# Attention pass of a four-layer graph network: the transposed one-hot rows of the score expansion are made on ScalarE instead of VectorE

## The chip, the cores and the metric

The kernel runs on one core of a Trainium2 chip. The metric is the time of one execution on the device in microseconds (us). The engines are named as in the profile: PE (TensorE), ACT (ScalarE), DVE (VectorE), POOL (GpSimd) and SP (SyncE, which here only issues DMAs). Each engine runs its own instructions in order and waits for the others by semaphores.

## What is computed

Four graph layers follow one another, each added to its input and normalised. The graph has 6250 nodes and 206250 edges, sorted by destination. The change touches only the first layer, a graph attention:

```
x_proj = (x @ W_gat.T).reshape(N, H, C)          # H = 4 heads, C = 32
a_src = einsum('nhc,hc->nh', x_proj, att_src)
a_dst = einsum('nhc,hc->nh', x_proj, att_dst)
e = leaky_relu(a_src[src] + a_dst[dst], 0.2)
alpha = exp(e - segment_max(e, dst)[dst]);  alpha /= segment_sum(alpha, dst)[dst] + 1e-16
agg = segment_sum(alpha * x_proj[src], dst)
x = layernorm(x + elu(agg + bias + x @ W_skip.T))
```

The second and third layers (sums over neighbours, done with a stored matrix of edge counts), and the fourth (an edge network with edge features) are left as they are.

## The kernel before

The attention pass walks over the edges in 1664 steps of 128 edges. Four steps are a batch (416 batches), eight batches a chunk (52 chunks). `run_batches` (L430) writes the same software pipeline out on every engine: a list of stages, each a lag and a function. In slot q of the loop an engine calls each stage's function for batch q minus its lag, in the order of the list; the loop body has 16 slots, two chunks. The order of the lists is thus the order of the instructions on each engine, and nothing reorders them.

The stages in question, by engine:

- POOL (`gat_rows`, L763 and on) issues one indirect DMA per step (L774), which gathers 128 rows of 132 numbers from `tab_proj` into a ring of 64 steps (16 batches). Before batch q it waits for `s_gseg`, the segment sums of batch q - 16, which PE makes in slot q - 3.
- SP (L645): for every eighth batch the masks of a chunk (`chunk_masks`, L632 and on: L639, two of L641, L642), for every second batch the places of the edges, copied to all 128 partitions (`gat_places`, L629, 256 KB, into `gplaces`), and two slots late the store of the edge counts (`store_columns`, L622), which waits for ACT's three copies of that batch (`s_acp`).
- DVE: one-hot matrices for the edge counts (`window_onehot`, L1615), the segment maximum of a chunk as a chain of small operations in the chunk's first four slots (`maximum_hop`, L1697 to L1778), the multiplied messages (L1649), their one-hots (L1631), the additions to the sums (L1674), and `onehot_rows` (L1623): a comparison of `gplaces` with the partition's number that gives the transposed one-hots `ghotT` of a batch, 128 x 512 in bf16.
- PE: `expand_scores` (lag 1, L959) multiplies `ghotT` by the destinations' scores; `count_edges` (lag 1, L946) counts the edges; `message_sums` (lag 13, L992) sums the messages; `turn_chunk` (lag 8, L969 to L981) turns a chunk's scores for the segment maximum.
- ACT: `chunk_scores` (lag 8: in a chunk's first slot the scores of its 32 steps are copied out of the gathered rows, L1246, which waits for all of these gathers; two Exp later, L1251 and L1254), and `copy_columns` (lag 1): the two count banks of a batch to fp8 (L1228, L1236), the expanded scores (L1231), and after each bank a relu that sums what lies beyond the exact range (L1218).

Below, the slot in which the scores of a chunk are copied is called slot 0 of the chunk; slots 1 to 7 follow. In slot 0, DVE's first scan (L1697) and all that stands behind it on PE and DVE wait for the copy of the scores.

`work` and `X` in the rows below are two large tiles of SBUF that hold most of these buffers in turn: `gplaces` and `ghotT` lie in `X`, the gathered rows and the scores in `work`.

Of the kernel before, what the change touches and what calls it, by code (L numbers as in the profile page):

```python
# [5 lines left out]
ALU = mybir.AluOpType  # L6
ACT = mybir.ActivationFunctionType
# [14 lines left out]
BATCH = 4  # L22
# [20 lines left out]
def gnn(nc, A, out):  # L43
# [49 lines left out]
    with ExitStack() as ctx:  # L93
        def sb(name, shape, dt=F32):
            return ctx.enter_context(nc.sbuf_tensor(name, shape, dt))

        def sem(name):
            return ctx.enter_context(nc.semaphore(name))
# [94 lines left out]
        gplaces = hop.take(2 * ROWS * P, BF16).rearrange("p (b j e) -> p b j e", b=2, j=ROWS)  # L193
        ghotT = hop.take(2 * BATCH * P, BF16).rearrange("p (q j e) -> p q j e", q=2, j=BATCH)
# [35 lines left out]
        sidx = sb("sidx", [P, 5, CH])  # L230
# [94 lines left out]
        s_amm = sem("adjacency_counts_added")  # L325
# [19 lines left out]
        fall = Pass("fallback")  # L345
        s_gidx = sem("gat_indices_ready")
        s_ghotT = sem("gat_onehotT_ready")
        s_gplaces = [sem(f"gat_place_rows_landed{i}") for i in range(2)]
        s_mask = [sem(f"chunk_masks_landed{i}") for i in range(2)]
        s_half = sem("expanded_parts_added")  # L350
# [75 lines left out]
        def early_batch(i, q, n):  # L426

            return isinstance(i, int) and i == 0 and q < n

        def run_batches(eng, stages, loads=None, in_body=IN_BODY):  # L430

            most, bodies = max(lag for lag, _ in stages), STEPS // (BATCH * in_body)

            def body(i, peeled):
                for q in range(in_body):
                    if loads and q % 4 == 0:
                        loads(i, q // 4)
                    for lag, fn in stages:
                        if q >= lag:
                            fn(i, q - lag)  # L440
                        elif not peeled:
                            fn(i - 1, q - lag + in_body)
            body(0, True)
            with eng.Fori(1, bodies) as i:
                body(i, False)
            for q in range(most):
                if loads and q % 4 == 0:
                    loads(bodies, q // 4)
                for lag, fn in stages:
                    if q < lag:  # L450
                        fn(bodies - 1, q - lag + in_body)
# [414 lines left out]
        def message_bank(j):  # L866

            return PS[:, 6 + j // 2, (j % 2) * AW:(j % 2 + 1) * AW]
# [313 lines left out]
        def _(act):  # L1182
            requests = [0]

            def serve(out_, in_, func, scale=1.0):

                requests[0] += 1
                act.wait_ge(s_areq, requests[0])
                nc.scalar.activation(out_, in_, func, scale=scale).then_inc(s_arep, 1)
# [27 lines left out]
            def beyond_exact(k, counts):  # L1217
                nc.scalar.activation(counts, counts, ACT.Relu, bias=limit, accum_out=excess[:, k:k + 1]).then_inc(s_excess, 1)  # L1218

            def copy_columns(i, q):  # L1220
# [15 lines left out]
                nc.scalar.copy(astage[:, 2 * (q % 4) + 1, :], PS[:, 3 + q % 2 * 2, 0:AC], saturate=False).then_inc(s_acp, 1)  # L1236
                beyond_exact(2 * q + 1, PS[:, 3 + q % 2 * 2, 0:AC])

            def chunk_scores(i, q):
                c, half, x = 2 * i + q // CHUNK, q // CHUNK, q % CHUNK  # L1240
                if x == 0:
                    for k in range(CHUNK):
                        act.wait_ge(s_got[half * CHUNK + k], 64 * i + 64)
                    if not early_batch(i, q, CHUNK):
                        act.wait_ge(s_turn, 4 * c)
                    nc.scalar.copy(scores_in.rearrange("p (t h) -> p t h", h=H), rows_in[:, half * UNROLL:(half + 1) * UNROLL, P:P + H]).then_inc(s_scores, 1)  # L1246
                elif x == 2:
                    act.wait_ge(s_hop, c * HOPS + 22)
                    if not early_batch(i, q, CHUNK):
                        act.wait_ge(s_rescale, 3 * c)  # L1250
                    nc.scalar.activation(factor, factor_z[:, 2, 0, :], ACT.Exp).then_inc(s_factor, 1)  # L1251
                elif x == 3:
                    act.wait_ge(s_hop, (c + 1) * HOPS)
                    nc.scalar.activation(rows_in[:, half * UNROLL:(half + 1) * UNROLL, P:P + H], zl[:, 0], ACT.Exp).then_inc(s_p, 1)  # L1254
            run_batches(act, ((8, chunk_scores), (1, copy_columns)), None, 16)
            serve(selfs[:, 3], selfs[:, 3], ACT.Exp)
            serve(TC, TC, ACT.Exp)
            norm()
# [131 lines left out]
        def _(dve):  # L1390
            v = nc.vector
# [218 lines left out]
            def window_onehot(rows_of, cols, values):  # L1610
                def fn(i, q):
                    if not early_batch(i, q, 2):
                        dve.wait_ge(s_amm, 2 * (i * 16 + q) - 2)
                    at = bass.ds((i * 16 + q) * WINDOWS, WINDOWS)
                    v.tensor_tensor(rows_of[:, q % 2], iota_lo[:, 0:cols, :], across(values[:, at], cols), ALU.is_equal).then_inc(s_ahot, 1)  # L1615
                return fn

            def onehot_rows(i, q):
                n, b = i * 16 + q, q // 2 % 2
                dve.wait_ge(s_gplaces[b], i * 64 + 16 * (q // 4 + 1))  # L1620
                if not early_batch(i, q, 2):
                    dve.wait_ge(s_amm, 2 * n - 3)
                v.tensor_scalar(ghotT[:, q % 2].rearrange("p j e -> p (j e)"),  # L1623
                                gplaces[:, b, (q % 2) * BATCH:(q % 2 + 1) * BATCH, :].rearrange("p j e -> p (j e)"),
                                sidx[:, 0, 0:1], None, ALU.is_equal).then_inc(s_ghotT, 1)

            def message_onehot(i, q):
                if not early_batch(i, q, 2):
                    dve.wait_ge(s_gseg, 2 * (i * 16 + q - 1))
                at = i * 2 * UNROLL + q * BATCH  # L1630
                v.tensor_tensor(D[:, q % 2 * BATCH:(q % 2 + 1) * BATCH, :], across(bank_iota, BATCH), free(dloc[:, bass.ds(at, BATCH)], P),  # L1631
                                ALU.is_equal).then_inc(s_D, 1)
# [31 lines left out]
            def add_message_sums(j):  # L1664
                def fn(i, q):
                    n = i * 16 + q
                    if q % CHUNK == 0 and j == 0:
                        dve.wait_ge(s_rescale, 3 * (2 * i + q // CHUNK) + 3)
                    if j % 2 == 0:
                        dve.wait_ge(s_gseg, 2 * n + 1 + j // 2)  # L1670
                    if not (j == 0 and early_batch(i, q, 1)):
                        dve.wait_ge(s_gadd, BATCH * n + j)
                    a = ACC[:, bass.ds(group(q * BATCH + j), 1), :].rearrange("p a c -> p (a c)")
                    v.tensor_tensor(a, a, message_bank(j), ALU.add).then_inc(s_gadd, 1)  # L1674
                return fn
# [105 lines left out]
            def keep_excess(i, q):  # L1781
                if q % 4 == 3:
                    m = i * 4 + q // 4
                    dve.wait_ge(s_excess, 8 * m + 8)
                    if not (q == 3 and early_batch(i, q, 4)):
# [3 lines left out]
            run_batches(dve, ((14, rescale), (14, add_message_sums(0)), (8, maximum_hop(0)), (0, window_onehot(LO, P, win_lo)),  # L1789
                              (14, add_message_sums(1)), (8, maximum_hop(1)), (12, messages), (8, maximum_hop(2)),  # L1790
                              (14, add_message_sums(2)), (0, window_onehot(KEY, KEYS, win_key)), (8, maximum_hop(3)),
                              (14, add_message_sums(3)), (0, onehot_rows), (8, maximum_hop(4)),
                              (12, message_onehot), (4, next_indices), (4, keep_excess)), loads, 16)
            release(dve, regs)
            dve.free_register(chunk_group)
# [205 lines left out]
            def add_step(j):  # L2001
                def fn(i, q):
# [3 lines left out]
                    if not (j == 0 and early_batch(i, q, 1)):  # L2006
                        dve.wait_ge(s_add, BATCH * n + j)
                    a = ACC[:, bass.ds(group(q * BATCH + j), 1), 0:P].rearrange("p a c -> p (a c)")
                    v.tensor_tensor(a, a, PS[:, 4 + q % 2, j * P:(j + 1) * P], ALU.add).then_inc(s_add, 1)  # L2009
                return fn  # L2010
            run_batches(dve, ((4, add_step(0)), (0, onehot_rows), (4, add_step(1)), (1, preactivation), (4, add_step(2)),
                              (4, add_step(3))), loads)
            dve.wait_ge(s_add, STEPS)
# [105 lines left out]
```

## Time and profile before

| | |
|---|---|
| time, median of 3 runs | 5750.98 us (5749.8 to 5753.75) |
| the profiled execution | 5749.51 us, span of its instructions 5747.6 us |
| busy over the span | PE 4323.5 us (75%), DVE 3291.0 (57%), ACT 2345.6 (41%), POOL 3346.6 (58%) |
| attention pass, 300 to 2400 us: busy of 2100 | PE 1683.2, DVE 1718.7, POOL 1597.4, ACT 912.9 |
| granted TensorE clock in that stretch | 0.51 of full speed |

The attention pass takes from about 158 us (the first gather) to 2423 us (the last addition of its sums). A row of a timeline or of a group gives a start or a busy time, the line of the kernel, what is written and read, and in square brackets or behind the bar the time for which the engine stood idle before it and what ended most of that. What a DMA's issue takes on its queue is not how long its data take to land.

### The profile page before, as it was taken

The numbers are of one execution on the slowest core, as the hardware profiler recorded it, in microseconds if no ns is written. First come the engines' busy times: TensorE is split into PE (matmuls) and PEld (weight loads), VectorE is DVE, ScalarE is ACT, GpSimd is POOL, SyncE is SP. The second block draws the span as 40 slices with busy tenths as digits, with TensorE's granted clock in tenths as the row PEclk, the third lists the DMA queues.
The fourth block names the chain that finished last, engine by engine and source line by source line (L and its number), as shares of the span: only waits on it lengthen the run. The fifth ranks groups of instructions, "written<-read, shape, count | busy, mean of one in ns | idle before, by whom it ended". The sixth has DMA issues, their size and how long they took to land.

```text
span 5747.6 us, 131299 instructions
## 1 busy us (share of the span) xinstructions
PE 4323.5 (75%) x30266; PEld 3605.1 (63%) x30267; DVE 3291.0 (57%) x10211; ACT 2345.6 (41%) x6652; POOL 3346.6 (58%) x3402
## 2 busy tenths in 40 slices
PE   3578878878778888629999996777777777777763
PEld 2466666666666666518888995566566566665652
DVE  6778888888888888872222344443443444444446
ACT  2344444444444444202220014555555555555543
POOL 4677777777777777300000007777777777777730
PEclk9555555555555555569999997888888888888886
DMA  4344444444444344302226654444444444444420
GB/s 116 89 99 96 99 96 98 99 96 98 98 96 99 95 99 99 89 18 84 84 74 213 196 160 108 107 104 105 105 104 107 104 104 107 104 106 105 104 50 23
DMA packets 532711, 579.76 MB, mean 101 GB/s; under 512 B 314446, under 2 KB 402934, under 8 KB 532455
## 3 DMA queue, kind: packets, MB, share of 16 engines
q1 hardware_dynamic: 423945, 351.49, 21.9%
q0 software_dynamic: 108512, 225.86, 17.2%
q14 instruction: 213, 1.74, 0.1%
q8 instruction: 41, 0.67, 0.0%
HBM read 522.03 MB, written 54.92 MB: 100 GB/s over the span
## 4 chain that ended last, share of the span: by engine, by line
POOL 31%; PE 31%; issue 18%; DVE 10%; DMA 3%; DVEq 3%; ACT 2%; POOLq 1%; SPq 0%; ACTq 0%
POOL work L794 27%; PE PS L1011 12%; PE PS L992 8%; POOL work L774 4%; PE PS L946 4%; DMA work<-tab_proj,idx 2%; DVE ACC L1674 2%; DVE region L1615 1%; PE PS L977 1%; PE PS L1164 1%; DVEq L839 1%; POOL work L739 1%; PE PS L959 1%; PE PS L1065 1%; ACT X L1236 0%
## 5 line engine op out<-in xcount | busy, mean ns | idle before, releaser
L794 POOL DMA_INDIRECT work<-tab_ps,idx x1664 | 1577.3, 948 | 1585.1 <-DMA tab_ps<-region 1078.1
L774 POOL DMA_INDIRECT work<-tab_proj,idx x1664 | 1704.5, 1024 | 525.7 <-issue 489.4
L992 PE MATMUL PS<-work,X 128*128 128x138 f32 x3328 | 1003.3, 456 | 265.9 <-DVE ACC L1674 260.3
L992 PEld LDWEIGHTS PS<-work,X 128*128 128x128 f32 x3328 | 797.8, 323 | 452.1 <-DVE ACC L1674 230.2
L1134 PE MATMUL PS<-work,region 128*128 128x128 f32 x3328 | 590.5, 332 | 421.5 <-DVE ACC L2009 348.5
L1998 DVE TENSOR_TENSOR PS<-work,PS 128x512 f32<-128x512 f32 x416 | 289.0, 695 | 973.6 <-DMA work<-tab_ps,idx 939.2
L1134 PEld LDWEIGHTS PS<-work,region 128*128 128x128 f32 x3328 | 510.7, 234 | 461.9 <-DVE ACC L2009 440.9
L946 PE MATMUL PS<-region 128*128 128x98 bf16 x3328 | 742.8, 358 | 3.1
L1011 PE MATMUL PS<-region,work 128*128 128x384 bf16 (+1 forms) x4802 | 561.3, 279 | 132.6 <-DVEq L1862 129.1
L1332 ACT ACTIVATE work<-PS 128x512 f32<-128x512 f32 x416 | 248.4, 597 | 967.7 <-DVE PS L1998 962.5
L2009 DVE TENSOR_TENSOR ACC<-ACC,PS 128x128 f32 x1664 | 470.0, 282 | 263.9 <-DVE ACC L2009 107.3
L1011 PEld LDWEIGHTS PS<-region,work 128*128 128x128 fp8e4 x4802 | 509.8, 158 | 173.9 <-issue 134.5
L1674 DVE TENSOR_TENSOR ACC<-ACC,PS 128x138 f32 x1664 | 480.0, 288 | 178.2 <-issue 113.8
L1341 ACT ACTIVATE work<-iota,dloc 128x128 bf16<-128x128 f32 x1664 | 526.2, 390 | 0.0
L1615 DVE TENSOR_TENSOR region<-region 128x1024 bf16<-128x1024 bf16 x832 | 514.5, 619 | 7.6 <-PE PS L946 2.3
L946 PEld LDWEIGHTS PS<-region 128*128 128x128 bf16 x3328 | 464.4, 153 | 72.8
L1122 PE MATMUL PS<-region 128*128 x4992 | 486.7, 245 | 0.1
L1218 ACT ACTIVATE PS<-PS,limit 128x392 f32<-128x392 f32 x832 | 483.3, 581 | 0.0
L1117 PE MATMUL PS<-wts,region 64*128 64x128 f32 x3328 | 382.7, 361 | 113.3 <-ACT region L1325 108.2
L1122 PEld LDWEIGHTS PS<-region 128*128 128x128 bf16 x4992 | 379.9, 109 | 101.5 <-issue 36.1
L1117 PEld LDWEIGHTS PS<-wts,region 64*128 64x128 f32 x3328 | 288.3, 240 | 218.0 <-ACT region L1325 179.4
L1228 ACT CAST X<-PS 128x392 fp8e4<-128x392 f32 x416 | 201.3, 484 | 419.3 <-PE PS L946 411.6
(365 smaller groups left out, 5328.3 us busy)
## 6 DMA issues: line engine op xcount, KB each, us to landing
work<-adj SPq DMA_DIRECT2D x147, 784.0 KB, 4.2
X<-place_rows SPq DMA_DIRECT2D x208, 256.0 KB
work<-place_rows SPq DMA_DIRECT2D x208, 256.0 KB
work<-in_edge_attr SPq DMA_DIRECT2D x1664, 32.0 KB
adj<-X SPq DMA_DIRECT2D x416, 98.0 KB, 1.7
work<-tab_proj,idx POOLq DMA_INDIRECT x1664, 2.5
work<-tab_ps,idx POOLq DMA_INDIRECT x1664
X<-masks SPq DMA_DIRECT2D x52, 96.5 KB
```

Of the source, the lines that this page charges most:

```text
L774: nc.gpsimd.indirect_dma_start(out=rows_in[:, k, 0:XW], out_offset=None, in_=tab_proj, in_offset=bass.IndirectOffsetOnAxis(ap=idx[:, k % U ...
L794: nc.gpsimd.indirect_dma_start(out=edge_got[:, q, PLACE[j], :], out_offset=None, in_=tab_ps, in_offset=bass.IndirectOffsetOnAxis(ap=idx[:, ...
L946: mm = nc.tensor.matmul(PS[:, 2 + q % 2 * 2 + h, (t % 4) * KEYS:(t % 4 + 1) * KEYS], LO[:, q % 2, :, t], KEY[:, q % 2, :, t], start=True, ...
L992: mm = nc.tensor.matmul(message_bank(j), D[:, k % 8, :], rows_in[:, k, :], start=True, stop=True)
L1011: mm = nc.tensor.matmul(PS[:, j, 0:3 * w], cols[:, :, h], table[:, h, :, :].rearrange("p k c -> p (k c)"), start=(h == 0), stop=(h == HI - 1))
L1117: nc.tensor.matmul(edge_sum_step(q, j), efT[h * DE:(h + 1) * DE, q % 2, j // 2, :], wts[h * DE:(h + 1) * DE, 13, :], start=j < 2, stop=Fal ...
L1122: mm = nc.tensor.matmul(o, hotT[:, q % 2, j, :], part[:, bass.ds(g, 1), :].rearrange("p a c -> p (a c)"), start=False, stop=part is dst_en ...
L1134: mm = nc.tensor.matmul(o, hot[:, q % 4, j, :], silu_out[:, q % 4, PLACE[j], :], start=True, stop=True)
L1218: nc.scalar.activation(counts, counts, ACT.Relu, bias=limit, accum_out=excess[:, k:k + 1]).then_inc(s_excess, 1)
L1341: nc.scalar.activation(edge_dist[:, j, :], iota[:], ACT.Abs, bias=dloc[:, bass.ds(n * BATCH + j, 1)], scale=-1.0).then_inc(s_edist, 1)
L1615: v.tensor_tensor(rows_of[:, q % 2], iota_lo[:, 0:cols, :], across(values[:, at], cols), ALU.is_equal).then_inc(s_ahot, 1)
L1674: v.tensor_tensor(a, a, message_bank(j), ALU.add).then_inc(s_gadd, 1)
```

## The change

The one-hots are no longer made by one comparison on DVE but by two operations on ACT: first the absolute value of (partition number - place), written into `ghotT` itself, then, once this is complete (`s_gdist`, a new semaphore), relu(1 - distance) in place, which is one where the distance is zero and zero elsewhere. The stage has lag 0 as on DVE and stands first in ACT's list, ahead of the copy of the scores (lag 8) and of the copies of the counts (lag 1). Its waits are those of before: the place rows have landed, and PE has read the one-hots of two batches ago.

```diff
+        s_gdist = sem("gat_place_distances_ready")
...
+            def onehot_rows(i, q):
+                n, b, o = i * 16 + q, q // 2 % 2, ghotT[:, q % 2].rearrange("p j e -> p (j e)")
+                act.wait_ge(s_gplaces[b], i * 64 + 16 * (q // 4 + 1))
+                if not early_batch(i, q, 2):
+                    act.wait_ge(s_amm, 2 * n - 3)
+                nc.scalar.activation(o, gplaces[:, b, (q % 2) * BATCH:(q % 2 + 1) * BATCH, :].rearrange("p j e -> p (j e)"),
+                                     ACT.Abs, bias=sidx[:, 0, 0:1], scale=-1.0).then_inc(s_gdist, 1)
+                act.wait_ge(s_gdist, n + 1)
+                nc.scalar.activation(o, o, ACT.Relu, bias=1.0, scale=-1.0).then_inc(s_ghotT, 1)
...
-            run_batches(act, ((8, chunk_scores), (1, copy_columns)), None, 16)
+            run_batches(act, ((0, onehot_rows), (8, chunk_scores), (1, copy_columns)), None, 16)
...
-            def onehot_rows(i, q):
-                n, b = i * 16 + q, q // 2 % 2
-                dve.wait_ge(s_gplaces[b], i * 64 + 16 * (q // 4 + 1))
-                if not early_batch(i, q, 2):
-                    dve.wait_ge(s_amm, 2 * n - 3)
-                v.tensor_scalar(ghotT[:, q % 2].rearrange("p j e -> p (j e)"),
-                                gplaces[:, b, (q % 2) * BATCH:(q % 2 + 1) * BATCH, :].rearrange("p j e -> p (j e)"),
-                                sidx[:, 0, 0:1], None, ALU.is_equal).then_inc(s_ghotT, 1)
...
-                              (14, add_message_sums(3)), (0, onehot_rows), (8, maximum_hop(4)),
+                              (14, add_message_sums(3)), (8, maximum_hop(4)),
```

ACT at the start of the loop body (slot 0 of a chunk), before. `work<-work` is the copy of the scores, `X<-PS` and `dst_parts<-PS` are the copies of the counts and of the expanded scores:

```order
L1245 ISA
L1246 COPY work<-work 128x128
L1223 REGISTER_ALU
L1226 ISA
L1228 CAST X<-PS 128x392
```

The same place after the change (all lines are one higher up to here and twelve from here on); `X<-X,sidx` is the absolute value, `X<-X` the relu:

```order
L1244 ISA
L1245 ACTIVATE X<-X,sidx 128x512
L1247 REGISTER_ALU
L1248 ACTIVATE X<-X 128x512
L1254 ISA
L1256 ISA
L1257 COPY work<-work 128x128
L1224 REGISTER_ALU
L1227 ISA
L1229 CAST X<-PS 128x392
```

The copy of the scores, and all of ACT's queue behind it, now stands behind the two new operations, and so behind their wait for the place rows of the newest batch.

DVE at the end of the same slot, before:

```order
L1674 TENSOR_TENSOR ACC<-ACC,PS 128x138
L1620 REGISTER_ALU
L1622 REGISTER_ALU
L1623 TENSOR_SCALAR X<-X,sidx 128x512
L1629 ISA
L1631 ISA
L1631 TENSOR_TENSOR X<-PS,dloc 128x512
```

And after:

```order
L1676 TENSOR_TENSOR ACC<-ACC,PS 128x138
L1631 ISA
L1633 ISA
L1633 TENSOR_TENSOR X<-PS,dloc 128x512
```

The comparison is gone from between the last addition of a slot and the one-hots of the messages. PE, POOL and SP issue the same instructions in the same order as before.

## Rows read from the trace of the kernel before

**Rows 1.** Costliest groups: count, busy us, mean ns, idle; then L774 by itself

```profile
L774 POOL DMA_INDIRECT work<-tab_proj,idx x1664 | 1704.5, 1024 | 525.7 <-issue 489.4
...
L774 POOL DMA_INDIRECT work<-tab_proj,idx x1664: 940/945/2235, 158.1 to 2371.8; - x185
  PE PS L992: 15.6, 51
```

**Rows 2.** L1246 by itself; ACT's timeline: start us, us, engine line

```profile
L1246 ACT COPY work<-work x52: 300/302/417, 212.2 to 2377.2; 128x128 f32<-128x128 f32 x52
...
1015.00 0.30 ACT L1246 COPY work<-work 128x128 f32<-128x128 f32 x1 [3.43 <-DMA work<-tab_proj,idx]
...
1056.56 0.30 ACT L1246 COPY work<-work 128x128 f32<-128x128 f32 x1 [1.15 <-DMA work<-tab_proj,idx]
...
1100.49 0.30 ACT L1246 COPY work<-work 128x128 f32<-128x128 f32 x1 [3.55 <-DMA work<-tab_proj,idx]
```

**Rows 3.** Timeline of SP's queue, loads for slot 0

```profile
241.83 0.35 SPq L629 DMA_DIRECT2D X<-place_rows  x1
...
1055.10 0.36 SPq L629 DMA_DIRECT2D X<-place_rows  x1
...
1094.07 0.62 SPq L639 DMA_DIRECT2D X<-masks  x1
...
1097.06 0.37 SPq L629 DMA_DIRECT2D X<-place_rows  x1
```

**Rows 4.** Timeline of ACT, slots 5 to 7

```profile
1086.46 0.49 ACT L1228 CAST X<-PS 128x392 fp8e4<-128x392 f32 x1 [0.74 <-PE PS L946]
...
1092.41 0.48 ACT L1236 CAST X<-PS 128x392 fp8e4<-128x392 f32 x1 [1.30 <-PE PS L946]
...
1096.73 0.20 ACT L1218 ACTIVATION_READ_ACCUMULATOR PS<-PS,limit 128x1 f32 x1
```

**Rows 5.** Timelines of SP and DVE, start of the pass

```profile
190.04 0.83 SPq L629 DMA_DIRECT2D X<-place_rows  x2
193.74 0.42 DVE L1623 TENSOR_SCALAR X<-X,sidx 128x512 bf16<-128x512 bf16 x1 [5.03 <-DMA X<-place_rows]
...
199.80 0.43 SPq L629 DMA_DIRECT2D X<-place_rows  x1
204.12 0.35 DVE L1623 TENSOR_SCALAR X<-X,sidx 128x512 bf16<-128x512 bf16 x1 [2.80 <-DMA X<-place_rows]
...
212.78 0.35 SPq L629 DMA_DIRECT2D X<-place_rows  x1
216.03 0.35 DVE L1623 TENSOR_SCALAR X<-X,sidx 128x512 bf16<-128x512 bf16 x1 [0.78 <-DMA X<-place_rows]
```

**Rows 6.** ACT, fourth layer: by line and shape, then timeline

```profile
L1341 ACT ACTIVATE work<-iota,dloc 128x128 bf16<-128x128 f32 x1632 | 516.1, 390 | 0.0
...
4005.54 1.26 ACT L1341 ACTIVATE work<-iota,dloc 128x128 bf16<-128x128 f32 x4
4006.84 0.63 ACT L1343 ACTIVATE region<-work 128x512 f32<-128x512 bf16 x1
4007.37 0.35 ACT L1325 COPY region<-PS 128x256 f32<-128x256 f32 x1
```

**Rows 7.** Timelines of DVE, slot 0, and PE, slot 6

```profile
1060.65 0.35 DVE L1623 TENSOR_SCALAR X<-X,sidx 128x512 bf16<-128x512 bf16 x1
...
1062.69 0.28 DVE L1712 COPY region<-PS 1x128 f32<-1x128 f32 x1 [0.82 <-PE PS L973]
...
1090.32 1.29 PE L992 MATMUL PS<-work,X 128*128 128x138 f32 x4 [0.52 <-DVE ACC L1674]
```

**Rows 8.** Timelines of POOL and DVE, two gathers

```profile
1005.82 1.19 POOL L774 DMA_INDIRECT work<-tab_proj,idx  x1 [0.30 <-issue]
...
1009.80 0.94 POOL L774 DMA_INDIRECT work<-tab_proj,idx  x1 [0.30 <-issue]
1009.87 0.35 DVE L1623 TENSOR_SCALAR X<-X,sidx 128x512 bf16<-128x512 bf16 x1
```

## The prediction

> **What bounds the kernel now.** I read the busy shares first: none is near full in the attention pass, so the bound has to be a queue or a chain. The costliest groups give it. The 1664 gathers of POOL are busy for 1704.5 us, 1.024 us each, and nearly all idle time before them (489.4 of 525.7 us) is "issue", some 0.30 us before each, in which POOL waits for nothing [rows 1]. For PE it waits 15.6 us in all. A chunk of 32 gathers thus costs 32 x 1.33 = 42.5 us. Line L1246 by itself says the same from the other end: the 52 copies of the scores start from 212.2 to 2377.2 us, which is 51 periods of 42.45 us [rows 2]. The last gather's landing is what ended ACT's wait before each of the three copies shown. So the attention pass is bound by POOL; PE, DVE and ACT catch up in slots 1 to 7 of a chunk and then stand still for some microseconds in slot 0. Nothing is gained by relieving them, unless it relieves POOL, and nothing is lost by loading them, unless a loop without POOL becomes longer than 42.45 us. The chain of waits on the page is no guide here: it hops between engines within each chunk.
>
> **Removed from DVE.** 416 comparisons of 0.35 us, as the one in [rows 8], some 145 us of DVE's time. In slot 0 the comparison starts at 1060.65, after the last addition that PE waits for, and DVE then stands idle for 0.82 us before L1712, for PE's transposes [rows 7]; in slots 1 to 3 the chain of the segment maximum has the same form. In slots 4 and 5 PE is back to back. In slot 6 PE waits 0.52 us for an addition [rows 7], and a DVE that is up to 0.27 us earlier there may shorten that. So the slots of a chunk get shorter by 0 to 0.27 us; I take 0.1.
>
> **Added to ACT.** The fourth layer makes one-hots by the same two operations. The relu over 128 x 512 takes 0.63 us there, starts 0.04 us after the last absolute value has ended (4005.54 + 1.26 = 4006.80) and the next operation starts 0.10 us before its end [rows 6]. The absolute value over 128 elements is 0.390 us [rows 6]. From 128 to 512 elements the copy of 128 (0.302) and the relu of 512 (0.63) differ by 0.33 us [rows 2, 6], so I take 0.72. The pair delays what stands behind it by 0.72 + 0.04 + 0.63 - 0.10 = 1.3 us; bounds 1.1 (both as short as 0.6 us) and 1.5 (both 0.72 and no overlap). That is 416 x 1.3 = 540 us more on ACT. In slots 5 and 6 ACT is idle for only 0.74 us before L1228 [rows 4], so that copy comes some 0.6 us late. PE writes the same bank only two batches later, and I see nobody who waits for it. The Trainium skill, ScalarE: Activation LUTs, section What ACT_TABLE_LOAD costs, gives about 280 ns + 0.833 ns per element for an operation with its bias from a tile, 0.71 us here; two of them without overlap would be an estimated 1.42 us, and my period below 0.1 us longer. Its section Rules for kernel authors says to do relu and the like on VectorE; the rows of this case have 0.34 us against 1.3.
>
> **The wait that moves.** This is the term that decides. The one-hots of batch q wait for its place rows. On DVE the comparison stood at the end of slot 0; on ACT it stands at the head, in front of the copy of the scores. Where are the place rows by then? SP loads them behind the store of batch q - 3, for which ACT's L1236 of slot 6 must have ended (1092.41 + 0.48 = 1092.89), and behind the masks of a new chunk: L639 at 1094.07, then three more, then L629 at 1097.06 [rows 3, 4]. ACT has finished slot 7's work at 1096.93 (1096.73 + 0.20) [rows 4]. So ACT reaches the new operations when the load has only just been issued. How long it takes, the start of the pass shows, where DVE waited for it: from issue to DVE's start 3.70, 4.32 and 3.24 us [rows 5]. The first and the last of these come straight behind a chunk's masks, as those in question; I take 3.5, with 3.2 and 4.3 as the ends.
>
> The copy of the scores can then start 3.5 + 1.3 = 4.8 us after the issue of L629. That makes a loop without POOL: copy of the scores, six slots and a bit of PE and DVE, L1236 of slot 6, SP's store and masks, L629, landing, two operations of ACT, next copy of the scores. From one copy of the scores to L629 it was 1055.10 - 1015.00 = 40.10 and 1097.06 - 1056.56 = 40.50 us [rows 2, 3]; mean 40.3, odd and even chunks. No part of these 40.3 us waits for POOL, as the gathers are ahead within a chunk. The new period is 40.3 - 0.1 + 3.5 + 1.3 = 45.0 us against 42.45. It replaces POOL's, it is not added: POOL, held by its ring, will wait for PE some 2.5 us per chunk.
>
> **The sum.** First copy of the scores: it needs L629 of 212.78, landed for DVE at 216.03 [rows 5], plus 1.3: 217.3, 5.1 us later than 212.2. Second: L629 came at 241.83 [rows 3], 29.6 us after the first copy, so 29.6 + 4.8 = 34.4 us. Then 49 periods of 45.0. The last chunk's slot 0 lies behind the loop, where no new one-hots are made: there ACT's own work is done 1096.93 - 1056.56 = 40.4 us after the copy before, and the gathers have landed. In all 34.4 + 49 x 45.0 + 40.4 = 2279.8 us against 2165.0, so + 114.8, and + 5.1 at the start: 120 us. The drain after the last copy and the other three layers stay. The profiled execution took 5749.5 us, 5870 with this; the median of the runs is 1.5 us above it, so 5871.
>
> With the ends of the unknown costs the period is 44.3 (load 3.2, pair 1.1, DVE 0.27) to 46.1 us (4.3, 1.5, 0): 5837 to 5925. The upper end needs each load to take what one did behind two stores; I think 5850 to 5895 is the forecast's own range.
>
> **Rivals.**
> - POOL stays the bound and gets a little faster. A gather takes 0.94 us undisturbed and 1.024 on average: 140 us of stretching in all [rows 1]. The gather at 1005.82 took 1.19 us, with several DVE operations beside it; the one at 1009.80 took 0.94 although the comparison of 1009.87 lay wholly within it [rows 8]. A comparison that held up a gather whenever one began beside it would do so for a quarter of the 416 (0.34 of 1.33 us), for half its length each: 416 x 0.26 x 0.17 = 18 us. Time 5751 - 18 = 5733; by the row at 1009.80 the gain is nearer to nothing. The Trainium skill, GPSIMD Engine Reference, section Specifications, states that GpSimd shares its SBUF interfaces with VectorE and contends with VectorE's 2-port modes and with two SBUF inputs; a bf16 comparison with a scalar is of the first kind. By that rule the change is a gain, if nothing else binds. Against it: the loop above is 2.5 us per chunk longer than POOL's. This rival decides from the point where the load lands within 1 us of its issue, or is issued 2.5 us earlier.
> - The same loop, but shorter than I think, because slots 1 to 7 gain more from DVE's relief (0.27 us in all of six slots would be 1.6 us per chunk): period 43.4, 49 x 1.6 = 78 us less, 5793. Against it: DVE's waits for PE in slots 0 to 3.
> - No change that can be told (0.2%, 11 us): the loop would have to be 42.6 us, only by both of the above together.
> - ACT becomes the bound of the slots too: if its late L1228 of slots 5 to 7 delayed the loads or PE by 0.6 us each, 1.8 us per chunk more, 5871 + 49 x 1.8 = 5959. Against it: L1236 in slot 6 waits 1.30 us for PE [rows 4], which takes up the delay.
>
> **How the numbers follow.** The forecast 70%, the shorter loop 13%, ACT as a bound 8%, POOL still the bound 6%, no change 3%. Faster by over 0.2% (what a measurement of this kernel can tell from none) is thus 0.06, within 0.2% 0.03, slower 0.91. The range, 5800 to 5915, takes in most of the shorter loop.
>
> **What would show it.** Right: starts of L1257 (the scores) some 45 us apart in each chunk; the absolute value of slot 0 waits about 3.5 us for the place rows; POOL waits for PE in each chunk, its gathers keep near 1.0 us; L774's group spans some 2330 us. L1699 still waits in slot 0, now for a copy of the scores that waits for ACT, not for a gather. Wrong: the scores' copy still released by a gather, or waits of PE for ACT in slots 4 to 7.

## The result, and the profile after

The changed kernel takes 5879.59 us (median of 4 runs, 5877.58 to 5881.55), the kernel before 5751.16 (5749.8 to 5753.75): a ratio of 1.0225, 95% interval 1.0212 to 1.0237. It is 128 us slower; forecast were 5871 us, range 5800 to 5915. The profiled execution took 5881.55 us, its span 5879.8.

First the page after: engines' busy time, then the group of ACT's new absolute value (busy us, mean ns, then the idle time before it).

```profile
PE 4317.9 (73%) x30266; PEld 3606.9 (61%) x30267; DVE 3182.2 (54%) x9795; ACT 2841.6 (48%) x7484; POOL 3387.9 (58%) x3402
...
L1245 ACT ACTIVATE X<-X,sidx 128x512 bf16<-128x512 bf16 x416 | 303.4, 729 | 264.2 <-DMA X<-place_rows 260.8
```

The work has moved as described: DVE has 109 us less than before, ACT 496 us more, and neither is near full. (The 416 comparisons took 143 us by themselves; where operations of an engine overlap, its busy time counts the stretch once.) The granted clock in the attention pass is 0.51 as before. What is new stands behind the last bar: ACT stood idle for 261 us until place rows had landed.

The lines by themselves, in the changed kernel: duration (min/median/max ns), first and last start, and below each what ended the engine's idle time before it (us, times), or, in the last row under L1257, who waited for it.

```profile
L775 POOL DMA_INDIRECT work<-tab_proj,idx x1664: 938/945/2227, 158.6 to 2503.6; - x185
  PE PS L993: 140.1, 188
...
L1257 ACT COPY work<-work x52: 286/294/303, 223.1 to 2509.2; 128x128 f32<-128x128 f32 x52
  DMA work<-tab_proj,idx: 0.9, 1
  PE PS L970: 314.9, 52
...
L1245 ACT ACTIVATE X<-X,sidx x416: 706/722/748, 193.0 to 2504.8; 128x512 bf16<-128x512 bf16 x139
  DMA X<-place_rows: 260.8, 101
```

Against [rows 1]: the gathers end 131.8 us later, and POOL waits for PE 188 times (140.1 us) instead of 51 times (15.6 us). POOL no longer bounds the pass; it is held by its ring. Not all of the 132 us is waiting: the idle time before the gathers is 616.9 us in all instead of 525.7, and the other 41 us are longer gathers (1745.7 us instead of 1704.5). Against [rows 2]: the 52 copies of the scores now run from 223.1 to 2509.2 us. From the second copy to the 51st, the period was 42.51 us and is 45.08. A gather released this copy once. In the kernel before it did so 45 times, as the rows of L1246 by itself say:

```profile
  DMA work<-tab_proj,idx: 113.2, 45
```

The chain of waits of the changed kernel from slot 5 of one chunk to the scores of the next (start us, us, what):

```profile
1145.07 0.33 SPq L623
...
1145.65 4.11 DMA X<-place_rows
...
1149.87 0.73 ACT X L1245
...
1151.16 0.36 ACT X L1229
...
1152.35 0.39 ACT X L1237
...
1152.90 0.33 SPq L623
...
1153.90 0.63 SPq L640
...
1154.72 0.65 SPq L642
```

This is the loop that the prediction drew: ACT's copies of the counts (L1229, L1237) release SP's store (L623), behind it come the masks (L640, L642) and then the load of place rows, and ACT cannot go on until these have landed. It also shows something the prediction had not drawn: the same pattern has already occurred in slot 6, two slots earlier, with a load of its own (4.11 us from 1145.65). How it ends, on SP's queue and on ACT:

```profile
1156.90 0.37 SPq L630 DMA_DIRECT2D X<-place_rows  x1
```

```profile
1149.87 0.72 ACT L1245 ACTIVATE X<-X,sidx 128x512 bf16<-128x512 bf16 x1 [0.94 <-DMA X<-place_rows]
...
1160.66 0.72 ACT L1245 ACTIVATE X<-X,sidx 128x512 bf16<-128x512 bf16 x1 [4.04 <-DMA X<-place_rows]
1161.41 0.63 ACT L1248 ACTIVATE X<-X 128x512 bf16<-128x512 bf16 x1
1162.18 0.30 ACT L1257 COPY work<-work 128x128 f32<-128x128 f32 x1
```

In [rows 3] and [rows 2] of the kernel before, the load was issued at 1097.06 and the scores were copied 3.43 us later without looking at it. Here 5.28 us lie between them (1156.90 to 1162.18), 4.04 of it in the wait.

### The profile page after: what moved, and what is told of

The parts are those of the page before. It is cut to its first block, busy times and chain, and to the rows that moved or that the text cites. A ratio compares the mean times of both kernels' runs of the same rounds, so it can differ in the third digit from the quotient of the medians.

```text
span 5879.8 us, 132015 instructions
## 1 busy us (share of the span) xinstructions
PE 4317.9 (73%) x30266; PEld 3606.9 (61%) x30267; DVE 3182.2 (54%) x9795; ACT 2841.6 (48%) x7484; POOL 3387.9 (58%) x3402
## 4 chain that ended last, share of the span: by engine, by line
PE 28%; POOL 26%; issue 16%; DVE 9%; DMA 6%; ACT 5%; SPq 3%; DVEq 2%; POOLq 1%; ACTq 0%
POOL work L795 26%; PE PS L1012 12%; DMA X<-place_rows 6%; PE PS L993 6%; PE PS L947 3%; DVE ACC L1676 2%; ACT X L1245 1%; SPq L642 1%; ACT X L1237 1%; PE PS L960 1%; PE PS L978 1%; PE PS L1165 1%; DVE region L1626 1%; ACT PS L1219 1%; SPq L623 1%
## 5 line engine op out<-in xcount | busy, mean ns | idle before, releaser
L775 POOL DMA_INDIRECT work<-tab_proj,idx x1664 | 1745.7, 1049 | 616.9 <-issue 456.0
L1626 DVE TENSOR_TENSOR region<-region 128x1024 bf16<-128x1024 bf16 x832 | 517.6, 623 | 22.0 <-PE PS L947 17.1
L1245 ACT ACTIVATE X<-X,sidx 128x512 bf16<-128x512 bf16 x416 | 303.4, 729 | 264.2 <-DMA X<-place_rows 260.8
```

The costliest lines, as they stand in the source:

```text
L775: nc.gpsimd.indirect_dma_start(out=rows_in[:, k, 0:XW], out_offset=None, in_=tab_proj, in_offset=bass.IndirectOffsetOnAxis(ap=idx[:, k % U ...
```

## The experiments

My theory: the wait for the place rows at the head of ACT's queue in slot 0 closes a loop longer than POOL's. Rivals: it is the amount of ACT's work; or the gathers of POOL are held up more than before (1.049 us each, against 1.024).

### The wait alone, and the work alone

The kernel before, with the wait put at the head of ACT's list and nothing else:

```diff
+            def bare_wait(i, q):
+                act.wait_ge(s_gplaces[q // 2 % 2], i * 64 + 16 * (q // 4 + 1))
-            run_batches(act, ((8, chunk_scores), (1, copy_columns)), None, 16)
+            run_batches(act, ((0, bare_wait), (8, chunk_scores), (1, copy_columns)), None, 16)
```

> Kernel before (DVE makes the one-hots), with only a wait of ACT for the place rows of batch q at the head of each slot and no operation behind it. Theory L: the loop is 40.3 + 3.6 = 43.9 us per chunk without the pair, 1.4 us above POOL's, so 49 x 1.4 = 70 us more: 5810 to 5835 us. Rival W and rival P: 5751, as no engine has more or less to do.

Measured: 5839.35 us (5837.68 to 5844.14), ratio 1.0155 (1.0138 to 1.0172). The copy of the scores by itself, in this kernel:

```profile
L1246 ACT COPY work<-work x52: 302/303/304, 218.5 to 2464.1; 128x128 f32<-128x128 f32 x52
...
  DMA X<-place_rows: 203.1, 51
```

A wait that does no work costs 88 of the 128 us, although the same rows were already waited for on DVE. In 51 of 52 chunks it is what the scores wait for. The period is 44.33 us, a little more than the 43.9 expected, and the time lies 4 us above the expected range.

The other half: the kernel before, with the same pair of operations at the same place, but over a constant and into a buffer that nobody reads, so that it waits for no load:

```diff
+            def extra_pair(i, q):
+                o = extra[:, q % 2]
+                nc.scalar.activation(o, extra_in, ACT.Abs, bias=sidx[:, 0, 0:1], scale=-1.0).then_inc(s_gdist, 1)
+                act.wait_ge(s_gdist, i * 16 + q + 1)
+                nc.scalar.activation(o, o, ACT.Relu, bias=1.0, scale=-1.0)
+            run_batches(act, ((0, extra_pair), (8, chunk_scores), (1, copy_columns)), None, 16)
```

> Kernel before (DVE makes the one-hots), with the same two operations of ACT at the same place over a constant of the same size, into a buffer that nobody reads, and without the wait for place rows. Theory L: ACT does them in its idle time ahead of slot 0, the copy of the scores stays released by the gathers: 5748 to 5760 us. Rival W: 5860 to 5890 us. A mixture would show as a time between, with the copy of the scores released by ACT's own work.

Measured: 5756.24 us (5753.34 to 5760.86), ratio 1.0011 (1.0001 to 1.0021). The amount of work costs 5 us, so the second theory falls. The period is 42.56 us, and POOL never stands still before a gather for longer than its usual 0.31 us, except at the start of the pass and for 4 us behind DVE's indices. The first copy of the scores comes 7.7 us later (219.9 us instead of 212.2), the last only 2.3 us later (2379.5 instead of 2377.2). One point of theory L missed: the gathers release only 2 of the 52 copies; the others start right behind ACT's own pair. So the pair uses up the time that ACT had left in slot 0, without becoming the bound. The wait alone (88) and the work alone (5) do not add up to 128. The work is nearly free only as long as nothing critical stands behind a wait ahead of it.

### Three ways to shorten the loop

The changed kernel, with the copy of the scores ahead of the one-hots on ACT:

```diff
-            run_batches(act, ((0, onehot_rows), (8, chunk_scores), (1, copy_columns)), None, 16)
+            run_batches(act, ((8, chunk_scores), (0, onehot_rows), (1, copy_columns)), None, 16)
```

> Changed kernel, but on ACT the copy of the scores stands ahead of the two new operations; DVE stays relieved, ACT does the same work. Theory L (the loop place rows, pair, copy of the scores sets the period): in slot 0 the place rows no longer stand in front of the scores, so POOL's 42.5 us per chunk bind again, the copy of the scores is released by a gather in most chunks, and the time is 5745 to 5775 us (the later start of the pass, up to 10 us, stays). Rival W (ACT has too much work per chunk, wherever it stands): 5860 to 5890 us, as the amount of work is the same. Rival P (the gathers are stretched by DVE's other one-hots, 1.049 us against 1.024): 5790 us or more, since 42 us of stretching stay.

Measured: 5761.7 us (5757.74 to 5767.51), ratio 1.0019 (1.001 to 1.0029). The copy of the scores in this kernel:

```profile
L1257 ACT COPY work<-work x52: 302/302/328, 219.9 to 2388.6; 128x128 f32<-128x128 f32 x52
...
  DMA work<-tab_proj,idx: 116.0, 47
```

The order of two stages in one list returns 118 of the 128 us: gathers release the copy again (47 times) and the period is 42.67. POOL is the bound again. The remaining 10 us are in the gathers (1.031 us each, 1715.6 in all, 11.1 more than before).

The changed kernel, with the place rows ahead of the masks on SP's queue:

```diff
-            run_batches(sp, ((0, chunk_masks), (0, gat_places), (2, store_columns)), None, 16)
+            run_batches(sp, ((0, gat_places), (0, chunk_masks), (2, store_columns)), None, 16)
```

> Changed kernel, but SP issues the place rows of slot 0 ahead of the chunk's four loads of masks, which takes them 3.0 us forward. ACT's list is that of the changed kernel. Theory L: the loop is 45.1 - 3.0 = 42.1 us, under POOL's 42.5, so the time falls to 5750 to 5780 us (some of the start's 11 us stays; the segment maximum may wait for its masks now). Rival W: no change from 5880. Rival P: 5840 or more.

Measured: 5799.31 us (5797.84 to 5799.8), ratio 1.0084 (1.0068 to 1.0101). It missed: the load is issued 3.0 us earlier (37.09 us after the copy of the scores, against 40.10), but the period only falls from 45.08 to 43.50. From the load's issue to the absolute value it now takes 4.66 us instead of 3.58, from there to the scores 1.78 instead of 1.40. Half of the chunks are worse than the other half, those whose slot 0 is the first slot of the loop body. ACT's timeline there, in this kernel:

```profile
1122.41 0.72 ACT L1245 ACTIVATE X<-X,sidx 128x512 bf16<-128x512 bf16 x1 [2.43 <-issue]
1123.16 0.63 ACT L1248 ACTIVATE X<-X 128x512 bf16<-128x512 bf16 x1
1124.90 0.30 ACT L1257 COPY work<-work 128x128 f32<-128x128 f32 x1 [1.10 <-issue]
```

and the loads of that slot on SP's queue:

```profile
1117.27 0.35 SPq L630 DMA_DIRECT2D X<-place_rows  x1
1117.91 0.62 SPq L640 DMA_DIRECT2D X<-masks  x1
1118.72 1.44 SPq L642 DMA_DIRECT2D X<-chain_rows  x2
```

The load now has the masks behind it instead of ahead. And at the loop's first slot ACT's idle time ends with "issue": by the profile, what it waited for was there. In the other chunks the scores follow 1.29 us after the absolute value, without a gap. So the theory's size for this edit was wrong by half; that moving the load shortens the loop is right. Nor is all that remains the loop's: of the 48 us above the kernel before, 32 are longer gathers (1736.9 us in all), and 18 are additional idle time before them (544.0 us).

The changed kernel, with SP's store one slot later, so that the load no longer stands behind ACT's latest copies:

```diff
-            run_batches(sp, ((0, chunk_masks), (0, gat_places), (2, store_columns)), None, 16)
+            run_batches(sp, ((0, chunk_masks), (0, gat_places), (3, store_columns)), None, 16)
```

> Changed kernel, but SP stores the counts of a batch three slots late instead of two, so that the place rows of batch q stand behind the store of batch q - 4, one slot earlier. ACT's list is that of the changed kernel. Theory L: L630 of slot 0 is issued 3 to 4 us earlier than in the changed kernel and the loop is 41 to 42 us, under POOL's 42.5; in the chunks at the start of the loop body some of it may be given back, as with the rows ahead of the masks. 5755 to 5795 us. If the slots 4 to 7 of ACT were the bound: 5860 or more.

Measured: 5773.85 us (5771.53 to 5774.64), ratio 1.0037 (1.0024 to 1.0051), period 42.88. The copy of the scores in this kernel:

```profile
L1257 ACT COPY work<-work x52: 285/302/303, 220.4 to 2399.1; 128x128 f32<-128x128 f32 x52
...
  DMA work<-tab_proj,idx: 43.0, 24
```

The loop can be cut on SP's side as well as on ACT's: with the store a slot later nearly all of the loss is gone, with ACT's order as in the change. The 22 us that are left are longer gathers (1726.1 us in all, 21.6 more than before); the idle time before them is that of before (525.6 us). This and the bare wait together show the loop as drawn. All three edits together:

```diff
+            run_batches(sp, ((0, gat_places), (0, chunk_masks), (3, store_columns)), None, 16)
+            run_batches(act, ((8, chunk_scores), (0, onehot_rows), (1, copy_columns)), None, 16)
```

> Changed kernel with all three repairs: the copy of the scores ahead of the pair on ACT, the place rows ahead of the masks on SP, the store one slot later. ACT makes the one-hots, DVE does not. If the loop was all that made the change slow: POOL is the bound and only the slower start is left, 5748 to 5762 us. If DVE's relief helps POOL (less contention): down to 5735.

Measured: 5765.7 us (5759.85 to 5771.71), ratio 1.0027 (1.0017 to 1.0037). No better than the first alone, not below the kernel before, and 4 us above the expected range. The gathers tell why: 1721.8 us in all. With the loop repaired POOL bounds, and its gathers are slower than before the change.

### Does relieving DVE help the gathers?

The kernel before, without the comparison (DVE only counts its semaphore on):

```diff
+            link(v.memset(ghotT.rearrange("p q j e -> p (q j e)"), 0.0))
...
-                v.tensor_scalar(ghotT[:, q % 2].rearrange("p j e -> p (j e)"),
-                                gplaces[:, b, (q % 2) * BATCH:(q % 2 + 1) * BATCH, :].rearrange("p j e -> p (j e)"),
-                                sidx[:, 0, 0:1], None, ALU.is_equal).then_inc(s_ghotT, 1)
+                dve.sem_inc(s_ghotT, 1)
```

> Kernel before without the comparison on DVE and without the pair on ACT: the transposed one-hots stay zero, the expanded scores are left out of the result; DVE keeps the waits and the signal. It shows what DVE's relief alone is worth. If the comparisons hold up POOL's gathers: up to 18 us less, 5733 us. If POOL is the bound and they do not: 5745 to 5752 us.

Measured: 5761.17 us (5756.95 to 5767.57), ratio 1.0019 (1.001 to 1.0028). Both expectations missed: 145 us less work on DVE make the kernel 10 us slower, and the gathers take 1709.2 us instead of 1704.5. Four gathers in a row and what DVE did beside them show how they are held up, in this kernel:

```profile
1006.70 1.04 POOL L774 DMA_INDIRECT work<-tab_proj,idx  x1 [0.30 <-issue]
1008.04 1.18 POOL L774 DMA_INDIRECT work<-tab_proj,idx  x1 [0.30 <-issue]
1009.53 1.39 POOL L774 DMA_INDIRECT work<-tab_proj,idx  x1 [0.30 <-issue]
1011.22 1.19 POOL L774 DMA_INDIRECT work<-tab_proj,idx  x1 [0.30 <-issue]
...
1006.23 0.69 DVE L1616 TENSOR_TENSOR region<-region 128x1024 bf16<-128x1024 bf16 x1
...
1007.85 0.56 DVE L1616 TENSOR_TENSOR region<-region 128x784 bf16<-128x784 bf16 x1
...
1009.41 0.69 DVE L1616 TENSOR_TENSOR region<-region 128x1024 bf16<-128x1024 bf16 x1
...
1011.02 0.57 DVE L1616 TENSOR_TENSOR region<-region 128x784 bf16<-128x784 bf16 x1
```

Each gather starts while L1616 is already running (the one-hots of the edge counts, both inputs in SBUF), and is longer than 0.94 us by what is left of L1616 some 0.12 us after the gather's start. For the third: 1009.41 + 0.69 = 1010.10, less 1009.65, is 0.45; measured 1.39 - 0.94 = 0.45. The others come out at 0.10, 0.25 and 0.25, measured 0.10, 0.24 and 0.25. The multiplied messages (L1648, one input in PSUM), at 1007.05 and 1010.22, add nothing.

The whole trace says the same: L1616 had begun before 509 gathers and still ran 0.12 us after their start, and 499 of these were held up; where it began within the first 0.12 us of a gather, 1 of 40 was. In the kernel before the numbers of the same operation (L1615) are 394 of 396 and 1 of 55. It held up its gathers by 97.8 us in all there, and by 122.5 without the comparison.

So it matters whether an L1616 is running when a gather starts. My theory is that this is set by how DVE's slot of 3.45 to 4.3 us beats against POOL's 1.25, and that the comparison was a spacer in that beat. To test this, another spacer was put in its place, which reads and writes only PSUM:

```diff
                 dve.sem_inc(s_ghotT, 1)
+                if not early_batch(i, q, 2):
+                    dve.wait_ge(s_filler, i * 16 + q - 1)
+                v.tensor_copy(PS[:, 0, (2 + q % 2) * P:(3 + q % 2) * P], bank_iota).then_inc(s_filler, 1)
```

> The kernel without one-hots (the comparison and the pair both left out, expanded scores missing from the result), and at the comparison's place on DVE a copy of 128 fp32 from PSUM to PSUM, about as long (0.3 us) but with no operand in SBUF. Theory S (POOL is the bound, its gathers are held up by DVE's bf16 count one-hots, and how many meet them depends only on when DVE gets to them, which the 0.3 us set): the share of stretching that the comparison caused itself goes, the rest is as in the kernel before: gathers 1.020 us on average, time 5741 to 5749 us. Rival R (any relief or change of DVE around that place costs the 10 us that were seen, by chance of phase): 5755 to 5765 us.

Measured: 5707.11 us (5705.27 to 5708.01), ratio 0.9924 (0.991 to 0.9937), gathers 1665.4 us in all. Useless work on DVE makes the kernel 54 us faster than without it, and 44 faster than the kernel before. It again missed both expectations, which had the spacing at a few us. The groups of the gathers, without the filler and with it:

```profile
L774 POOL DMA_INDIRECT work<-tab_proj,idx x1664 | 1709.2, 1027 | 524.8 <-issue 463.9 <-PE PS L992 42.7 <-DMA tab_proj<-region 15.9
```

```profile
L775 POOL DMA_INDIRECT work<-tab_proj,idx x1664 | 1665.4, 1001 | 526.2 <-issue 462.0 <-PE PS L993 44.2 <-DMA tab_proj<-region 17.0
```

The count one-hots now hold up 332 gathers by 75.2 us in all, instead of 499 by 122.5.

### A version that is faster than both

The repaired change (all three edits) with this filler in DVE's list where the comparison stood:

```diff
-                              (14, add_message_sums(3)), (8, maximum_hop(4)),
+                              (14, add_message_sums(3)), (0, filler), (8, maximum_hop(4)),
```

> The kernel with all three repairs (ACT makes the one-hots, nothing waits for them in front of the copy of the scores) and the same filler on DVE. Theory S: gathers back from 1.035 to about 1.020 us, 25 us of POOL's time less, time 5741 to 5752 us with the slower start. Rival R: 5760 to 5770 us, as without the filler.

Measured: 5691.13 us (5686.74 to 5693.6), ratio 0.9895 (0.988 to 0.991). This kernel leaves nothing out, and is 59 us faster than the one before; both expectations missed, theory S by 50 us. The same with a filler of 64 elements instead of 128:

```diff
-                v.tensor_copy(PS[:, 0, (2 + q % 2) * P:(3 + q % 2) * P], bank_iota).then_inc(s_filler, 1)
+                v.tensor_copy(PS[:, 0, (2 + q % 2) * P:(2 + q % 2) * P + P // 2], bank_iota[:, 0:P // 2]).then_inc(s_filler, 1)
```

> The kernel with all three repairs and a filler of half the elements (64 instead of 128, some 0.07 us shorter). Theory M: the gathers' mean comes out somewhere between 0.993 (with the whole filler) and 1.035 us (without), and the time follows it, 5690 to 5760 us; the time is again span = that of the whole filler + 1664 x (difference of the means). Theory N: like the whole filler, 5691.

Measured: 5688.82 us (5684.18 to 5694.89), ratio 0.9886 (0.9871 to 0.9901). The two kernels are not told apart, as theory N had it. Theory M's mean between 0.993 and 1.035 us missed: it is 0.989. The gathers in the first and, in the second fence, in the other:

```profile
L776 POOL DMA_INDIRECT work<-tab_proj,idx x1664 | 1652.0, 993 | 522.4 <-issue 476.2
```

```profile
L776 POOL DMA_INDIRECT work<-tab_proj,idx x1664 | 1646.4, 989 | 525.0 <-issue 475.7
```

The count one-hots hold up 270 and 260 gathers, by 64.1 and 59.7 us.

Two more kernels say where the filler helps. The kernel before with the filler behind its comparison:

```diff
-                              (14, add_message_sums(3)), (0, onehot_rows), (8, maximum_hop(4)),
+                              (14, add_message_sums(3)), (0, onehot_rows), (0, filler), (8, maximum_hop(4)),
```

> Kernel before, with the filler (128 fp32 from PSUM to PSUM on DVE, 0.3 us) behind DVE's comparison; nothing else is changed and DVE has 0.3 us more per slot. Theory M (the gathers of POOL have a beat of 1.25 us, DVE's slots 4 to 7 one of 3.45 to 4.3 us, and how many gathers run into a bf16 count one-hot depends on how the two beats meet): the time moves with the gathers' mean, by 1664 x (mean - 1.024); its sign is open, a move of over 10 us is likely. Theory N (only that the comparison itself is gone and something stands in its place gives the gain): 5751 or slightly more.

Measured: 5745.03 us (5742.03 to 5749.84), ratio 0.9987 (0.9978 to 0.9996): 8 us, hardly anything, and less than the 10 us that theory M thought likely (gathers 1698.8 us; the count one-hots hold up 386 by 94.1 us). And the change as given, with the filler alone, at the place where the comparison stood:

> The changed kernel as it is, with the filler on DVE where the comparison stood. Theory L: the loop over place rows, pair and copy of the scores is the bound, POOL waits anyway; whether its gathers take 1.049 or 1.0 us changes nothing, and DVE's 0.3 us more in slots 4 to 6 lie beside ACT's wait for place rows in slot 6: 5875 to 5890 us. If POOL's stretched gathers had a part in the loss: 5850 or less.

Measured: 5892.76 us (5889.11 to 5893.23), ratio 1.0241 (1.0225 to 1.0256). Its gathers by themselves:

```profile
L776 POOL DMA_INDIRECT work<-tab_proj,idx x1664: 938/945/2226, 160.3 to 2514.0; - x185
...
  PE PS L994: 199.7, 137
```

The gathers need 1674.5 us instead of 1745.7, and POOL spends what it gains waiting for PE (199.7 us instead of 140.1). The kernel doesn't get faster (1.0241 against 1.0225; its time lies 3 us above theory L's range). That settles the third theory: in the change as given, the slower gathers are not on the path.

In the kernels that POOL bounds the span follows the sum of the gathers: 1646.4 gives 5688.8, 1652.0 5691.5, 1665.4 5706.0, 1698.8 5741.4, 1704.5 5747.6 (before), 1705.4 5752.8, 1709.2 5755.1, 1715.6 5758.6, 1721.8 5761.2 and 1726.1 5772.1. The difference of the two stays between 4039 and 4048 us.

## Why the prediction was right, and where it was not

- **The wait that moves: as predicted.** From the load's issue to the absolute value of slot 0 the mean is 3.58 us (predicted 3.5). From the copy of the scores to the issue it is 40.10 (40.2). The period is 45.08 (45.0). POOL waits for PE as foreseen, but of its 2.5 us more per chunk about a third are longer gathers, the rest idle time.
- **The pair on ACT: right in size.** The absolute value takes 0.722 us in the median, the relu 0.63, as in the fourth layer [rows 6]. From the start of the first to the scores it is 1.29 us in odd chunks, those in the middle of the loop body (predicted 1.3), where the two end to end would make 1.35. In the chunks that begin the loop body it is 1.52, which was not foreseen. Beside the bare wait the pair is worth only 0.75 us per chunk (45.08 - 44.33). Part of it fills time that ACT loses anyway: with the bare wait the scores come 3.86 us after the load's issue in odd chunks, but 4.31 in those that begin the loop body.
- **The start of the pass: mis-sized.** The term "5.1 us later" measured 10.9 (223.1 - 212.2). The prediction took the load's issue of before, 212.78. In the changed kernel it is at 218.29, as SP's queue shows:

```profile
218.29 0.34 SPq L630 DMA_DIRECT2D X<-place_rows  x1
```

  There SP's loads follow stores that wait for ACT, and the 1.3 us per batch add up while the pipeline fills. The kernel with the work and no wait bears this out: it is 7.7 us late at the same place. The second copy of the scores came after 36.3 us (predicted 34.4), the last after 41.0 (40.4). Start 5.8, second 1.9, 49 periods 3.9 and last 0.6 make the 12 us by which the last copy came later than forecast (132.0 against 120).
- **Relief of DVE in the slots: within its bounds, but partly by luck.** The prediction gave up to 0.27 us, all of it in slot 6, and nothing in slots 4 and 5. Slots 4 to 6 became shorter by 0.25, 0.22 and 0.27 us, 0.74 in all; but only 0.24 of it reached the load of slot 0 (40.34 to 40.10), since in slot 6 ACT waits for an earlier load of place rows (0.94 us, before the absolute value of 1149.87 above). "Copy of the scores, six slots and a bit of PE and DVE" left this link out.
- **The gathers: missed.** "Near 1.0 us" measured 1.049: the count one-hots (L1626) had begun before 531 gathers and held up 527, by 155.0 us in all; before, 396, 394 and 97.8 us. It cost nothing here, as the loop binds, but 10 us as soon as that is repaired.
- **The rival of a faster POOL fell**, and for a second reason besides the loop. Without the comparison the gathers got slower, 1709.2 us against 1704.5. In the kernel before, the comparison had begun before 43 gathers and held up 40 of them, by 6.2 us in all, not the 18 us of the rival. The rival's working counted a gather wherever a comparison began beside it; but a comparison that begins after the gather, as at 1009.87 beside the one of 1009.80 [rows 8], holds up nothing. The Trainium skill, GPSIMD Engine Reference, section Specifications, names VectorE's two-port modes and operations with two SBUF inputs as what GpSimd contends with. The traces agree for the comparison (40 of 43) and for the count one-hots (394 of 396), as long as the operation had begun before the gather; another operation with its inputs in SBUF, on a single partition (L1726), held up 2 of 46. Three operations with an input in PSUM (L1631, L1674, L1649) had begun before 185, 136 and 68 gathers and held up none.

ACT as a bound of the slots fell too (PE's wait for L1237 is 22.0 us in all, as before for L1236, 22.2; work alone +5 us), and so did the shorter loop (43.4 us; measured 45.08).

What stays open: why ACT loses 0.2 to 2.4 us in "issue" at the first slot of the loop body; and why the filler's spacing lets fewer count one-hots run at a gather's start. That they do is counted in the traces; that the beat of the two engines does it is argued and not shown, and the filler behind the comparison gained little. Which spacing is best was tried at two sizes only.

## What to carry to other kernels

Before moving an operation to an idle engine, find its slowest wait and ask what stands behind it in the new queue; here a bare wait for data that another engine had long waited for cost 88 us, and the order of two entries in a list returned 118. If a wait of the new engine is for a load whose queue waits for that engine, it is a loop: add it up and compare it with the bound of now. And where the bound is made of many short operations that another engine can hold up, look at what runs at their starts: taking work off a neighbour can shift it for the worse, as spacing it can for the better (5761 us without the comparison, 5707 with a spacer).

## What the hardware showed that I had not expected

- A gather of POOL (0.94 us) is held up by a count one-hot or a comparison of DVE (all inputs in SBUF) that has begun before it, until some 0.12 us before that operation ends: 1.39 us with 0.57 left at its start. Not every operation with its inputs in SBUF does this (L1726: 2 of 46). What DVE begins after the gather's start doesn't matter: 0.94 at 1009.80, with the comparison at 1009.87 [rows 8], and 54 of 55 gathers beside an L1615 that began in their first 0.12 us.
- DVE work from PSUM to PSUM costs POOL nothing: in the kernel without one-hots the filler had begun before 135 gathers and held up none. It made that kernel 54 us faster.
- A load of 256 KB took 3.5 us from issue to use when it was issued after a chunk's masks, 4.0 when the masks were issued behind it (both in the chunks in the middle of the loop body).
- ACT's idle time at the loop body's first slot ended with "issue" for 2.4 and 1.1 us, though in the other chunks it went straight on.
